# Six layer norms of a transformer block moved from ScalarE to GpSimd, and the written order of the engines' work drawn up anew

## The chip, the cores and the metric

The kernel runs on all 8 cores of one Trainium2 chip. Each core computes one batch entry of 1024 tokens by 256 features and exchanges nothing with the others. The metric is the device time in microseconds (us) of the slowest core. A profile shows one execution on the slowest of its cores. In the text PE is TensorE (PEld its weight load), DVE is VectorE, ACT is ScalarE, POOL is GpSimd, and SP is the engine that issues the DMAs.

## The reference, cut to what matters

```python
def attn(x):                                  # x: 8 x 1024 x 256, one batch entry per core
    xn = layernorm(x) * gamma + beta
    q, k, v = rope(heads(xn @ Wq + bq)), rope(heads(xn @ Wk + bk)), heads(xn @ Wv + bv)   # 16 heads of 16
    probs = softmax(causal(q @ k.T / 4))
    return x + heads_joined(probs @ v) @ Wo + bo
def ffn(x):
    prev = x shifted by one token (zeros first)
    xr, xk = mu_r * x + (1 - mu_r) * prev, mu_k * x + (1 - mu_k) * prev
    return sigmoid(xr @ W_r.T) * (square(relu(xk @ W_k.T)) @ W_v.T)
x = layernorm(x + attn(x))      # the first norm: (x - mean) / sqrt(var + eps), no gain
out = layernorm(x + ffn(x))     # the second norm
```

## The kernel before, in words

**Start.** The first layer norm, the projections of q, k and v and the rotation are made for both halves of 512 tokens. This part has a fixed order, and nothing of it is touched by the change except that it ends where the planned order begins.

**Attention.** There are 12 stages: the query tiles of 128 tokens 0 to 3, 4 to 5 and 6 to 7, each for four groups of 4 heads. A stage has a first pass ("max" steps: PE makes scores, L1299 with the causal mask at L1307, and DVE takes each row's maximum from PSUM, L932), a step that turns the maximum into an extra row of q (highest on DVE L943, split on POOL L785 to L789, mturn on PE L1363, mrow on DVE L952, then two DMAs), and a second pass ("weights" steps: PE makes the transposed scores at L1322, ACT takes their exponential from PSUM into `probs`, L1104). On diagonal units POOL zeroes what the mask excludes ("cut", L758). PE sums probabilities times values ("pv", L1382), and after a stage's last unit ACT copies the sum out ("osum", L1126), PE turns it (L1391), and DVE divides by the row sums (L962, L964). `probs` is a ring of 4 buffers. Scores of the two passes may be sent as a pair that runs on the upper and the lower rows of the PE array at once.

**Feed-forward.** The tokens are cut into five steps e = 0 to 4 of 2, 2, 2, 1 and 1 tiles of 128 tokens. Each is a chain: aturn (PE L1403), atT (ACT), oproj (PE L1182), y (DVE L975), moments1 (DVE L822, L827), rdev1 (POOL L676, L679), ln1, yturn (PE L1416), y1T (ACT L1141), dx (L811 on POOL for e under 3, L993 on DVE otherwise), xk (DVE L1003), kproj (PE L1425), xr (DVE L1003), relu and square (ACT L1148, L1153), rproj (PE), gate (ACT L1159), kv (PE), ff (DVE L1014), z (L794 on POOL for e under 3, else L1020 on DVE), moments2, rdev2, ln2, and the DMA out (L654). Steps 2, 3 and 4 use the buffers of steps 0, 1 and 1 again, and the chain of step 2 is planned only after step 0's output has been issued. With `EARLY = 3`, ln1 and ln2 of steps 0 to 2 run on ACT: two activations with scale `rdev` and bias `shift` (L1043), for which POOL first makes `shift` = -mean x rdev in two small instructions (L689, L692). Those of steps 3 and 4 run on DVE (L836).

**The order.** `attention_order()` is a planner that runs while the program is built. It keeps a clock and a free time for each engine, gives each step a cost in us, and picks the next PE step by a list of priorities that depends on what PE did last ("S" scores, "P" sums, "D" dense products and turns). In a list, 1 is a first-pass item, 2 a second-pass item, 12 a pair of both, T the turn of the maxima, P a sum and D a dense step; "!" adds a condition: for scores that DVE's or ACT's backlog is below `HUNGRY` (`STARVED` for single ones), for D that it has waited longer than `PATIENCE` us. The result, `STEPS`, is one list; every engine walks it and issues its own steps in that order, each behind the semaphores that its data need. So the costs set no time on the chip, only the order, and each engine's queue is strictly in order.

Of the kernel before, what the change touches and what calls it, by code (L numbers as in the profile page):

```python
# [8 lines left out]
ALU = mybir.AluOpType  # L9
# [5 lines left out]
P = 128  # L15
L, D = 1024, 256
# [53 lines left out]
START = 28.0  # L70

EARLY = 3
HUNGRY, STARVED, PATIENCE = 1.94, 1.05, 0.7
FIRST, LAST = ("split", "klow", "qlow"), ("x2",)
ORDER = {"S": ("12!", "T", "11!", "22!", "1!", "D!", "P", "12", "D", "2!"),
         "P": ("T", "12!", "11!", "1!", "22!", "D!", "2!", "12", "P", "D"),
         "D": ("12!", "11!", "22!", "2!", "1!", "P", "D!", "12", "D", "T")}


def packed(w):  # L80
# [40 lines left out]
def attention_order():  # L121
# [13 lines left out]

    def feed_forward(e):
        tiles = FEED[e][1] - FEED[e][0]
        wide = {"PE": 0.86, "ACT": 0.21, "DVE": 0.27, "POOL": 0.52}
        us = {k: v * tiles for k, v in wide.items()}
        early = e < EARLY  # L140
        return [
            (("aturn", e), "PE", 0.22 * tiles), (("atT", e), "ACT", us["ACT"] + 0.1), (("oproj", e), "PE", us["PE"]),
            (("y", e), "DVE", us["DVE"] + 0.1), (("moments1", e), "DVE", 0.5 * tiles), (("rdev1", e), "POOL", 1.4),
            (("ln1", e), *(("ACT", 0.45 * tiles) if early else ("DVE", 0.4 * tiles))),
            (("yturn", e), "PE", 0.22 * tiles), (("y1T", e), "ACT", us["ACT"] + 0.1),
            (("dx", e), *(("POOL", us["POOL"]) if early else ("DVE", us["DVE"] + 0.1))),
            (("xk", e), "DVE", 0.38 * tiles), (("kproj", e), "PE", us["PE"]), (("xr", e), "DVE", 0.38 * tiles),
            (("relu", e), "ACT", us["ACT"] + 0.1), (("square", e), "ACT", us["ACT"] + 0.1), (("rproj", e), "PE", us["PE"]),
            (("gate", e), "ACT", us["ACT"] + 0.1), (("kv", e), "PE", us["PE"]), (("ff", e), "DVE", us["DVE"] + 0.1),
            (("z", e), *(("POOL", us["POOL"]) if early else ("DVE", us["DVE"] + 0.1))),  # L150
            (("moments2", e), "DVE", 0.5 * tiles), (("rdev2", e), "POOL", 1.4),
            (("ln2", e), *(("ACT", 0.45 * tiles) if early else ("DVE", 0.4 * tiles))), (("out", e), "SP", 0.5)]

    def stage_maximum(n):
        return [(("highest", n), "DVE", 0.2)] * (STAGES[n][0] >= CT) + [
# [37 lines left out]
    for _ in range(200000):  # L193
# [68 lines left out]
        kind_mode = {"T": "D", "P": "P", "D": "D"}.get(pick, "S")  # L262
        at = max(now, issue)
        if kind_mode != mode:
            at = max(at, max(array) + 0.1)
        mode = kind_mode

        def stream(row, us):
# [15 lines left out]
        elif kind_mode == "S":  # L284
            for which in pick:
                if which == "1":
                    _, i = items[item]
                    t, half, heads, w, diagonal = ITEMS[n][i]
                    steps.append(("max", n, i))
                    end = stream(i % 2, len(heads) * (w + diagonal * 192) / 2400 + 0.005)  # L290
                    free["DVE"] = max(free["DVE"], end + 0.2) + len(heads) * w / 960 + 0.068
                    s1_read.append(free["DVE"] + 0.15)
                    item += 1
                    if item == len(items) or items[item][0] != n:
                        chains.append([free["DVE"] + 0.12, stage_maximum(n)])
                else:
                    U, heads = ENTRIES[entries[entry]]
                    steps.append(("weights", entries[entry]))
                    end = stream(entries[entry] % 2, len(heads) * WIDTH[U] / 2400 + 0.005)
                    free["ACT"] = max(free["ACT"], end + 0.2) + len(heads) * WIDTH[U] / 1200 + 0.05  # L300
                    s2_read.append(free["ACT"] + 0.17)
                    entry += 1
                    if entry == len(entries) or ENTRIES[entries[entry]][0] != U:
                        cut[U] = 1e9 if U in DIAGONAL else free["ACT"] + 0.2
                        if U in DIAGONAL:
                            chains.append([free["ACT"] + 0.13, [(("cut", U), "POOL", 0.6)]])
            if len(pick) == 2:
                partner[steps[-2]] = steps[-1]
        elif pick == "P":
            U, k = PIECES[piece]  # L310
            steps.append(("pv", U, k))
            end = stream(None, WIDTH[U] / (2 if WIDTH[U] > CH // 2 else 1) * 4 / 2400 + 0.027) + 0.2
            piece += 1
            probs_read.append(end)
            if U == LAST_UNIT[UNITS[U][0]] and piece == LAST_PIECE[U] + 1:
# [61 lines left out]
def program(nc, x, vectors, wq, wk, wv, bo, wo, wr, wkk, wvv, cos, sin, out):  # L377
    ctx = ExitStack()
    with ctx:
# [175 lines left out]
        def tiles_of(e):  # L555
            return FEED[e][1] - FEED[e][0]
# [14 lines left out]
        with nc.Block() as block:  # L571
# [88 lines left out]
            def _(pool):  # L660
# [23 lines left out]
                def normal_shift(norm, i, tiles, rdev_done):  # L684
# [7 lines left out]
                    pool.tensor_scalar(shift[:, n, 0:tiles], shift[:, n, 0:tiles], -1.0, 1.0, ALU.mult, ALU.mult)\  # L692
                        .then_inc(s_shift, 1)

                def late_low(n, c):

                    pool.wait_ge(s_high[n], 2 + c + 1)
                    pool.tensor_tensor(parts[n][:, 1, 1, c], rot[n][:, c, :], parts[n][:, 1, 0, c], ALU.subtract)\
                        .then_inc(s_low[n], 1)
# [50 lines left out]
                for step in STEPS:  # L750
# [8 lines left out]
                                           pattern=[[0, HG], [1, P]], channel_multiplier=-1).then_inc(s_cut, 1)  # L759
                    elif kind == "rdev1":  # L760
                        reciprocal_deviation(NORM1, step[1], tiles_of(step[1]), s_mv1, s_rdev1)
                        if step[1] < EARLY:
                            normal_shift(NORM1, step[1], tiles_of(step[1]), s_rdev1)
                    elif kind == "rdev2":
                        reciprocal_deviation(NORM2, step[1], tiles_of(step[1]), s_mv2, s_rdev2)
                        if step[1] < EARLY:
                            normal_shift(NORM2, step[1], tiles_of(step[1]), s_rdev2)
                    elif kind in ("klow", "qlow"):
                        late_low(kind[0], step[1])
                    elif kind == "split":  # L770
# [261 lines left out]
            def _(act):  # L1032
# [11 lines left out]
                                             scale=rdev[:, n, t:t + 1])  # L1044
                    ins.then_inc(done, 1)


                shifts_made, number_made = {}, 2
                for step in STEPS:
                    if step[0] in ("rdev1", "rdev2") and step[1] < EARLY:  # L1050
                        number_made += 2
                        shifts_made[step] = number_made

                def high(n, u):
                    sigma = 1.0 if u else scale[:, 0:1] if n == "q" else scale[:, 1:2]
                    act.wait_ge(s_scale, 1)
# [37 lines left out]
                for step in STEPS:  # L1094
                    kind = step[0]
                    if kind == "weights":
# [5 lines left out]
                        if U >= RING:  # L1102
# [1 line left out]
                        act.activation(probs[:, U % RING, heads[0]:heads[-1] + 1:2, 0:w],  # L1104
                                       banks[S2_BANKS[slot]][:, 0:w * len(heads)]
                                       .rearrange("p (h t) -> p h t", h=len(heads)), ACT.Exp).then_inc(s2_read[slot], 1)
                    elif kind == "ln1" and step[1] < EARLY:
                        e = step[1]
                        act.wait_ge(s_rdev1, e + 1)
                        if e in BEFORE:  # L1110
                            act.wait_ge(s_z, BEFORE[e] + 1)
                            act.wait_ge(*filled(("yturn", BEFORE[e])))
                        normalise(NORM1, e, tiled(y, e), tiled(y1, e), tiles_of(e), shifts_made["rdev1", e], s_y1)
                    elif kind == "ln2" and step[1] < EARLY:
                        e = step[1]
                        act.wait_ge(s_rdev2, e + 1)
                        if e in BEFORE:
                            act.wait_ge(s_out[BEFORE[e]], 16)
                        normalise(NORM2, e, tiled(z, e), tiled(zo, e), tiles_of(e), shifts_made["rdev2", e], s_zo)
                    elif kind == "osum":  # L1120
                        n = step[1]
                        w = (STAGES[n][1] - STAGES[n][0]) * P
# [357 lines left out]
```

## Time and profile before

| what | value |
|---|---|
| median of 3 runs | 203.12 us (202.52 to 203.34) |
| the profiled execution | 203.78 us, span 202.0 us on its slowest core |
| spans of the 8 cores | 198.3 to 202.0 us |
| PE busy | 185.7 us (92%) |
| DVE busy | 149.4 us (74%) |
| ACT busy | 114.8 us (57%) |
| POOL busy | 74.9 us (37%) |
| shares of the chain that ended last | PE 73%, DVE 13%, ACT 5%, issue 4%, DMA 2%, POOL 1% |

The span runs from the first to the last instruction of a core; the execution's time has 1.8 us more around it. PE's matmuls are pipelined and their ends are modelled, so a busy PE is not a PE at its peak. The chain is followed back from the last instruction, at each step to what released it.

### The profile page before, as it was taken

The page shows a single profiled execution, that of the slowest core. Times are in us where ns is not written, and L with a number is a line of the kernel's source. Part 1 is how long each engine was busy: PE and PEld are TensorE (multiplying, and loading weights), DVE is VectorE, ACT ScalarE, POOL GpSimd, SP SyncE. Part 2 cuts the span into 40 slices and gives each one's busy share as a digit, 9 for nine tenths or more (in the row PEclk, how much of TensorE's full clock was granted, in tenths as well). Part 3 has the DMA queues.
Part 4 walks back from the last instruction along what each step waited for, and adds up shares of the span by engine and source line. Part 5 has one row for each costly group of instructions (what it writes and reads, how often), then busy time and mean ns, then how long its engine had stood idle before and what let it go on. Part 6 is the DMA issues. An engine that isn't in the chain of part 4 may idle for free.

```text
span 202.0 us, 4871 instructions; the slowest of 8 cores (198.3 to 202.0 us)
## 1 busy us (share of the span) xinstructions
PE 185.7 (92%) x1738; PEld 106.7 (53%) x1738; DVE 149.4 (74%) x327; ACT 114.8 (57%) x244; POOL 74.9 (37%) x157
## 2 busy tenths in 40 slices
PE   6979999799999999989999999999999999799580
PEld 6944846455555444445465444455565553277560
DVE  0549999699989999998979989877953414137833
ACT  2244722500188688577873798858946598723340
POOL 3375920404143748743431441502103724202421
PEclk9999999999999999999999999999999999969979
DMA  5984655893323300000000000000000011000011
GB/s 123 226 250 112 203 155 105 199 269 111 80 84 90 78 2 4 4 2 2 4 3 3 0 5 0 4 1 3 5 3 0 3 55 52 0 3 0 0 52 52
DMA packets 12477, 11.85 MB, mean 59 GB/s; under 512 B 1733, under 2 KB 11942, under 8 KB 12454
## 3 DMA queue, kind: packets, MB, share of 16 engines
q1 hardware_dynamic: 12454, 11.55, 21.8%
q8 instruction: 14, 0.23, 0.5%
q14 instruction: 9, 0.07, 0.1%
HBM read 7.15 MB, written 4.26 MB: 56 GB/s over the span
## 4 chain that ended last, share of the span: by engine, by line
PE 73%; DVE 13%; ACT 5%; issue 4%; DMA 2%; POOL 1%; POOLq 0%; SPq 0%; ACTq 0%; DVEq 0%
PE bank L1382 18%; PE bank L1182 14%; PE bank L1299 10%; PE bank L1322 9%; DVE mx L932 8%; PE bank L1174 7%; PE bank L1425 4%; PE bank L1391 3%; ACT probs L1104 3%; DMA x_sb<-in_x 2%; PE bank L1307 2%; DVE stats L822 1%; PE bank L1403 1%; ACT osum L1126 1%; PE bank L1334 1%
## 5 line engine op out<-in xcount | busy, mean ns | idle before, releaser
L1104 ACT ACTIVATE probs<-bank 128x512 f32<-128x512 f32 (+2 forms) x160 | 79.3, 562 | 42.7 <-PE bank L1322 42.1
L932 DVE TENSOR_REDUCE mx<-bank 128x1 f32<-128x512 f32 (+3 forms) x160 | 91.9, 629 | 12.6 <-PE bank L1299 6.0
L1299 PE MATMUL bank<-k_stack,q_stack 48*128 48x512 f16 (+3 forms) x192 | 49.0, 328 | 2.2 <-ACT v_padded L1063 1.3
L1382 PE MATMUL bank<-probs,v_padded 128*32 128x256 f32 (+2 forms) x640 | 46.4, 369 | 1.1 <-ACT osum L1126 0.5
L1322 PE MATMUL bank<-q_stack,k_stack 50*128 50x256 f16 (+3 forms) x288 | 45.2, 273 | 0.3
L758 POOL TENSOR_SCALAR_AFFINE_SELECT probs<-probs 128x512 f32<-128x512 f32 x32 | 20.3, 637 | 46.8 <-ACT probs L1104 45.6
L1299 PEld LDWEIGHTS bank<-k_stack,q_stack 48*128 48x128 f16 x192 | 14.7, 93 | 27.8 <-issue 18.1
L1307 PE MATMUL bank<-mask 64*128 64x128 f16 (+2 forms) x192 | 24.8, 215 | 0.0
L1322 PEld LDWEIGHTS bank<-q_stack,k_stack 50*128 50x128 f16 x288 | 16.3, 94 | 11.8 <-issue 8.9
L1382 PEld LDWEIGHTS bank<-probs,v_padded 128*32 128x32 f32 x640 | 13.2, 108 | 14.9 <-issue 11.3
L1307 PEld LDWEIGHTS bank<-mask 64*128 64x128 f16 x192 | 16.6, 95 | 5.0
L1334 PE MATMUL bank<-k_stack,q_stack 48*128 48x512 f16 x70 | 17.5, 379 | 0.0
L1425 PE MATMUL bank<-xk,w_kk 128*128 128x256 f32 (+1 forms) x40 | 9.8, 396 | 2.4 <-DVE xk L1003 2.1
L676 POOL TENSOR_SCALAR vare<-mv 128x2 f32<-128x2 f32 (+2 forms) x12 | 2.3, 192 | 25.2 <-DVE mv L827 25.0
L1198 PE MATMUL bank<-ident 128*128 128x128 f32 x56 | 8.9, 338 | 1.6 <-POOL ident L703 1.6
L1198 PEld LDWEIGHTS bank<-ident 128*128 128x128 f32 x56 | 8.6, 180 | 1.6 <-POOL ident L703 1.6
L1425 PEld LDWEIGHTS bank<-xk,w_kk 128*128 128x128 f32 x40 | 7.3, 218 | 4.1 <-DVE xk L1003 2.5
L975 DVE TENSOR_TENSOR y<-x_sb,bank 128x512 f32<-128x512 f32 (+1 forms) x5 | 2.9, 577 | 8.5 <-PE bank L1182 8.5
L679 POOL TENSOR_TENSOR rdev<-vare,exponent 128x2 f32<-128x2 f32 (+2 forms) x12 | 8.6, 713 | 1.0
L1182 PE MATMUL bank<-w_r,xr 128*128 128x256 f32 x32 | 8.8, 418 | 0.0
L1182 PE MATMUL bank<-w_vv,ka 128*128 128x256 f32 x32 | 8.8, 417 | 0.0
L1063 ACT ACTIVATE v_padded<-bank 128x256 f32<-128x256 f32 x8 | 3.1, 382 | 9.8 <-PE bank L1182 9.8
(123 smaller groups left out, 242.3 us busy)
## 6 DMA issues: line engine op xcount, KB each, us to landing
k_stack<-k_parts SPq DMA_DIRECT2D x16, 96.0 KB, 2.5
q_stack<-q_parts SPq DMA_DIRECT2D x16, 96.0 KB, 3.6
k_parts<-parts_k SPq DMA_DIRECT2D x4, 256.0 KB, 4.3
q_parts<-parts_q SPq DMA_DIRECT2D x4, 256.0 KB, 4.0
out<-zo SPq DMA_DIRECT2D x3, 256.0 KB, 2.2
x_sb<-in_x SPq DMA_DIRECT2D x2, 256.0 KB, 4.0
x_sb<-in_x SPq DMA_DIRECT2D x1, 512.0 KB, 8.1
cos_sb<-in_cos SPq DMA_DIRECT2D x2, 256.0 KB, 7.3
```

Of the source, the lines that this page charges most:

```text
L758: pool.affine_select(out=tile, in_=tile, compare_op=ALU.is_ge, fill=0.0, base=0, pattern=[[0, HG], [1, P]], channel_multiplier=-1).then_in ...
L932: dve.tensor_reduce(mx[:, n % 2, half, at:at + 2 * tiles * (number - 1) + 1:2 * tiles], bank[:, 0:number * w].rearrange("p (h w) -> p h w" ...
L1104: act.activation(probs[:, U % RING, heads[0]:heads[-1] + 1:2, 0:w], banks[S2_BANKS[slot]][:, 0:w * len(heads)] .rearrange("p (h t) -> p h ...
L1174: ins = pe.matmul(bank[:, :], w_sb[n][:, k, c * P:(c + 1) * P], xnT[:, u, k, :], start=(k == 0), stop=(k == KC - 1))
L1182: ins = pe.matmul(bank[:, t * D:(t + 1) * D], src[:, k, t * P:(t + 1) * P], w_sb[w][:, k, :], start=(k == 0), stop=(k == KC - 1))
L1198: pe.transpose(banks[S2_BANKS[2]][:, 0:P], ident[:, :], ident[:, :])
L1299: ins = pe.matmul(banks[S1_BANKS[slot]][:, k * w:(k + 1) * w], q_st[base:base + STACK, pair, t * P:(t + 1) * P], k_st[base:base + STACK, p ...
L1307: ins = pe.matmul(area[:, :, w - P + j * HALF:w], mask[base:base + HALF, 0, j, :], mask[base:base + HALF, 1, j, j * HALF:].unsqueeze(1) .t ...
L1322: ins = pe.matmul(banks[S2_BANKS[slot]][:, k * w:(k + 1) * w], k_st[base:base + STACK + SHIFT, pair, j * P:(j + 1) * P], q_st[base:base + ...
L1334: pe.matmul(banks[bank][:, :], q_st[base:base + STACK, 0, 0:P], k_st[base:base + STACK, 0, 0:CH], start=True, stop=True, skip_group_check= ...
L1382: ins = pe.matmul(banks[ACC][VW * h:VW * (h + 1), o + part * w:o + (part + 1) * w], v_pad[:, j, g * HG + h, :], probs[:, U % RING, h, part ...
L1425: ins = pe.matmul(bank[:, m * width(e):(m + 1) * width(e)], w_sb["kk"][:, k, m * P:(m + 1) * P], turned(xk, e)[:, k, :], start=(k == 0), s ...
```

## The change

Three things are done. The ln1 and ln2 of steps 0, 1 and 2 are taken off ACT and given to POOL, as two `tensor_scalar` instructions each (subtract the mean, multiply by rdev), and POOL no longer makes `shift` for them. In the planner PE's costs are raised (a score by 0.017 us, a sum by 0.025 us, a dense product of a tile from 0.86 to 0.88 us, a change of kind by 0.005 us), the costs of rdev and of the norms are set to POOL's, and the priorities and their three thresholds are other ones. As a result the order of the steps is another one. The waits of each norm on other engines are the same as before, issued by POOL.

```diff
-HUNGRY, STARVED, PATIENCE = 1.94, 1.05, 0.7
+HUNGRY, STARVED, PATIENCE = 2.39, 1.12, 6.5
-ORDER = {"S": ("12!", "T", "11!", "22!", "1!", "D!", "P", "12", "D", "2!"),
-         "P": ("T", "12!", "11!", "1!", "22!", "D!", "2!", "12", "P", "D"),
-         "D": ("12!", "11!", "22!", "2!", "1!", "P", "D!", "12", "D", "T")}
+ORDER = {"S": ("T", "12!", "11!", "1!", "12", "D!", "22!", "P", "2!", "D"),
+         "P": ("12", "T", "11!", "12!", "22!", "1!", "D", "2!", "P", "D!"),
+         "D": ("T", "12!", "22!", "P", "D!", "1!", "12", "11!", "2!", "D")}
...
-        wide = {"PE": 0.86, "ACT": 0.21, "DVE": 0.27, "POOL": 0.52}
+        wide = {"PE": 0.88, "ACT": 0.21, "DVE": 0.27, "POOL": 0.52}
-            (("y", e), "DVE", us["DVE"] + 0.1), (("moments1", e), "DVE", 0.5 * tiles), (("rdev1", e), "POOL", 1.4),
-            (("ln1", e), *(("ACT", 0.45 * tiles) if early else ("DVE", 0.4 * tiles))),
+            (("y", e), "DVE", us["DVE"] + 0.1), (("moments1", e), "DVE", 0.5 * tiles), (("rdev1", e), "POOL", 0.9),
+            (("ln1", e), *(("POOL", 0.42 * tiles) if early else ("DVE", 0.4 * tiles))),
...
-            (("moments2", e), "DVE", 0.5 * tiles), (("rdev2", e), "POOL", 1.4),
-            (("ln2", e), *(("ACT", 0.45 * tiles) if early else ("DVE", 0.4 * tiles))), (("out", e), "SP", 0.5)]
+            (("moments2", e), "DVE", 0.5 * tiles), (("rdev2", e), "POOL", 0.9),
+            (("ln2", e), *(("POOL", 0.42 * tiles) if early else ("DVE", 0.4 * tiles))), (("out", e), "SP", 0.5)]
...
-            at = max(at, max(array) + 0.1)
+            at = max(at, max(array) + 0.105)
...
-                    end = stream(i % 2, len(heads) * (w + diagonal * 192) / 2400 + 0.005)
+                    end = stream(i % 2, len(heads) * (w + diagonal * 192) / 2400 + 0.022)
...
-                    end = stream(entries[entry] % 2, len(heads) * WIDTH[U] / 2400 + 0.005)
+                    end = stream(entries[entry] % 2, len(heads) * WIDTH[U] / 2400 + 0.022)
...
-            end = stream(None, WIDTH[U] / (2 if WIDTH[U] > CH // 2 else 1) * 4 / 2400 + 0.027) + 0.2
+            end = stream(None, WIDTH[U] / (2 if WIDTH[U] > CH // 2 else 1) * 4 / 2400 + 0.052) + 0.2
...
+                def normalise(norm, i, src, dst, tiles, rdev_done, done):
+                    n = norm + i
+                    pool.wait_ge(rdev_done, i + 1)
+                    for t in range(tiles):
+                        ins = pool.tensor_scalar(dst[:, t, :], src[:, t, :], mv[:, n, t, 0:1], rdev[:, n, t:t + 1],
+                                                 ALU.subtract, ALU.mult)
+                    ins.then_inc(done, 1)
...
-                        if step[1] < EARLY:
-                            normal_shift(NORM1, step[1], tiles_of(step[1]), s_rdev1)
+                    elif kind == "ln1" and step[1] < EARLY:
+                        e = step[1]
+                        if e in BEFORE:
+                            pool.wait_ge(s_z, BEFORE[e] + 1)
+                            pool.wait_ge(*filled(("yturn", BEFORE[e])))
+                        normalise(NORM1, e, tiled(y, e), tiled(y1, e), tiles_of(e), s_rdev1, s_y1)
...
-                        if step[1] < EARLY:
-                            normal_shift(NORM2, step[1], tiles_of(step[1]), s_rdev2)
+                    elif kind == "ln2" and step[1] < EARLY:
+                        e = step[1]
+                        if e in BEFORE:
+                            pool.wait_ge(s_out[BEFORE[e]], 16)
+                        normalise(NORM2, e, tiled(z, e), tiled(zo, e), tiles_of(e), s_rdev2, s_zo)
```

ACT's two branches for ln1 and ln2 (L1107 to L1119) and its table `shifts_made` are taken out.

## Rows read from the trace of the kernel before

**Rows 1.** Windows: stretch, its length, each engine's busy us (instructions), granted clock, DMA.

```profile
38.00:74.00 36.00, 35.11 (x413) 18.77 (x413) 33.99 (x68) 16.89 (x38) 14.71 (x27) 1.00 0.44 114
74.00:152.00 78.00, 76.53 (x881) 39.51 (x878) 68.33 (x147) 57.33 (x120) 27.70 (x58) 1.00 0.01 3
161.00:175.00 14.00, 13.44 (x152) 6.09 (x144) 3.19 (x11) 13.41 (x29) 4.17 (x11) 1.00 0.11 39
175.00:202.00 27.00, 17.94 (x81) 14.07 (x74) 14.01 (x39) 6.79 (x16) 6.74 (x14) 0.86 0.06 20
```

**Rows 2.** Waits, whole kernel: engine, line, releaser: us in total, times, longest.

```profile
PEld bank L1299 <- DVE mx L932: 7.4, 24, 0.4
PE bank L1425 <- DVE xk L1003: 2.1, 1, 2.1
```

**Rows 3.** The chain that ended last, 169 to 182 us: start, us, what.

```profile
172.05 0.45 ACT y L1043
...
172.86 1.61 ACT probs L1104 x3
174.47 0.14 issue
174.61 0.67 PE bank L1382 x8
...
177.65 3.57 PE bank L1425 x8
```

**Rows 4.** Timeline of ACT: start, us, engine, line, tiles, idle before.

```profile
161.07 1.10 ACT L1043 ACTIVATE zo<-z,shift,rdev 128x256 f32<-128x256 f32 x2
164.92 1.14 ACT L1043 ACTIVATE zo<-z,shift,rdev 128x256 f32<-128x256 f32 x2
171.88 1.13 ACT L1043 ACTIVATE y<-y,shift,rdev 128x256 f32<-128x256 f32 x2
```

**Rows 5.** Timeline of POOL.

```profile
158.79 0.71 POOL L679 TENSOR_TENSOR rdev<-vare,exponent 128x2 f32<-128x2 f32 x1
...
169.26 0.71 POOL L679 TENSOR_TENSOR rdev<-vare,exponent 128x2 f32<-128x2 f32 x1
170.04 0.20 POOL L689 TENSOR_TENSOR shift<-mv,rdev 128x2 f32<-128x2 f32 x1
170.32 0.19 POOL L692 TENSOR_SCALAR shift<-shift 128x2 f32<-128x2 f32 x1
170.47 0.64 POOL L758 TENSOR_SCALAR_AFFINE_SELECT probs<-probs 128x512 f32<-128x512 f32 x1
175.04 1.04 POOL L811 TENSOR_TENSOR dx<-y1T 128x512 f32<-128x512 f32 x1 [3.93 <-ACT y1T L1141]
```

**Rows 6.** Groups by shape: count, busy us, mean ns of one, idle before.

```profile
L1043 ACT ACTIVATE y<-y,shift,rdev 128x256 f32<-128x256 f32 x6 | 3.3, 615 | 0.0
L748 POOL TENSOR_SCALAR w_vv<-w_vv 128x512 f32<-128x512 f32 x1 | 0.9, 906 | 0.0
L803 POOL TENSOR_TENSOR x_sb<-x_sb,bias 128x256 f32<-128x256 f32 x2 | 1.4, 725 | 0.2
L692 POOL TENSOR_SCALAR shift<-shift 128x2 f32<-128x2 f32 x6 | 1.1, 191 | 0.5
```

**Rows 7.** Timeline of PE, DVE, POOL and SP about the feed-forward step 2.

```profile
162.42 0.66 PE L1403 MATMUL bank<-ident,oattn 128*128 128x128 f32 x4
171.25 0.86 PE L1382 MATMUL bank<-probs,v_padded 128*32 128x128 f32 x16 [0.23 <-POOL probs L758]
177.01 0.64 PE L1403 MATMUL bank<-ident,oattn 128*128 128x128 f32 x4 [0.83 <-DVE oattn L964]
187.73 1.41 POOL L794 TENSOR_TENSOR z<-z,y 128x512 f32<-128x512 f32 x1 [2.55 <-DVE z L1014]
187.94 1.61 DVE L1003 SCALAR_TENSOR_TENSOR xr<-dx,col,y1T 128x128 f32<-128x128 f32 x2
190.94 0.58 DVE L1003 SCALAR_TENSOR_TENSOR xr<-dx,col,y1T 128x128 f32<-128x128 f32 x2
```

**Rows 8.** One line's instructions: duration ns min/median/max, first and last start.

```profile
L943 DVE TENSOR_TENSOR mhigh<-mx x8: 154/158/606, 74.1 to 152.7; 128x8 f32<-128x8 f32 x8
```

**Rows 9.** Cores: span, mean granted clock; and one PE line of core 5's timeline.

```profile
core 5: 199.0 us, clock 1.000
core 6: 202.0 us, clock 0.982
177.84 1.99 PE L1425 MATMUL bank<-xk,w_kk 128*128 128x256 f32 x8
```

More of the change, by code:

```diff
@@ L1045, in normalise @@
                     ins.then_inc(done, 1)
[L1048 to L1052, printed above, removed]
                 def high(n, u):
@@ L1106, in _ @@
                                        .rearrange("p (h t) -> p h t", h=len(heads)), ACT.Exp).then_inc(s2_read[slot], 1)
[L1107 to L1119, printed above, removed]
                     elif kind == "osum":
```

## The prediction

> **What bounds the kernel now.** I read the page's shares first, then the windows of the planned part, the waits, the chain of its end, and last the timelines of ACT and POOL there. The windows [rows 1] show three regimes. From 38 to 152 us DVE is busy 102.3 of 114 us (33.99 + 68.33) while PE, whose ends are modelled, shows 111.6: the first pass is held by DVE's maxima and PE's streams together, and PE's weight loads wait 7.4 us for DVE to free a bank [rows 2]. From 161 to 175 us ACT is busy 13.4 of 14 and DVE 3.2: the exponentials and PE set the pace. From 175 to 202 us no engine is full; this is the serial chain of the last feed-forward steps, with steps 2, 3 and 4 all in it. In the chain of waits the reader is to see that about 172 us the path goes through ACT's ln1 of step 2, then through three exponentials and the last sum, and that from 177.65 us it goes through step 2's kproj [rows 3].
>
> **What is removed.** Twelve ACT activations of 615 ns leave; ACT issues a pair in 1.10 to 1.14 us [rows 4, 6], so about 6.7 us of ACT go. Where ACT isn't last this is worth nothing: both ln1 of steps 0 and 1 lie before 152 us, where DVE is last, and ln2 of step 2 stands in the tail, with only its output behind it. The two ln2 at 161.07 and 164.92 us stand in the stretch that ACT fills, but the chain until 169 us goes through PE, so I count 0 for them (bounds: 0 and the whole 2.24 us). The ln1 of step 2 at 171.88 us [rows 4] does stand on the path: the next exponentials begin at 172.86, so its going moves them up by 172.86 - 171.88 = 0.98 us. Late next is the sum before them on PE, which has its own scores ready. Taken: -1.0 us (bounds 0 and -1.13). POOL also loses twelve instructions of 0.19 us, in pairs that hold it from 170.04 to 170.51 us [rows 5, 6].
>
> **What is added to POOL.** Twelve tensor_scalar of 128x256. The trace has none of that size on POOL. The nearest is the tensor_scalar of 128x512 with 906 ns; with the 191 ns of a tiny one as the fixed part, half the elements give 0.19 + (0.906 - 0.191)/2 = 0.55 us; the other side is the two-operand 128x256 of 725 ns [rows 6]. Bounds 0.45 (half of 906) to 0.73; I take 0.53, as the operation is the same one, so a pair is 1.05 us against ACT's 1.1. In all POOL gains 6.4 us, loses 2.3 and stays near 79 of 202: never full. What matters is what is queued behind a pair. At the last diagonal unit the cut starts at 170.47 us right behind the shift, and PE waited 0.23 us for it [rows 5, 7]. With ln1 ahead of the cut it starts at 169.97 + 1.05 = 171.0, 0.55 us later, and that goes to PE's sum; with the cut ahead it starts up to 0.5 earlier. Bounds -0.2 to +0.6, taken +0.2 us.
>
> **Step 2 becomes ready earlier.** Its y1 was complete at 171.88 + 1.13 = 173.01; from the rdev's end at 169.97 POOL has it at 171.0, or 171.7 behind the cut [rows 4, 5]. So yturn, y1T, dx (now at 175.04) and xk can be 1.3 to 2.0 us earlier, and kproj can fill the hole that PE has between its last sum (ending 175.28) and the aturn at 177.01 [rows 3, 7] in place of standing behind it and ahead of step 4's oproj. At the high clock a kproj of step 2 is 1.99 us wide [rows 9]. If the order puts it ahead of the turn of the last sums, it delays that turn by what doesn't fit. Bounds 0 to -1.7; I take -0.5 us.
>
> **The new order.** By itself it moves no work: PE's and DVE's instructions are the same in number and size. In the first pass it can gain at most what DVE is idle, 11.7 us of 114 [rows 1], of which the 7.4 us of bank waits are the other way round (PE waits because DVE is full). A planner whose PE is dearer overlaps less on paper than before and can send dense products at better moments; PATIENCE at 6.5 us lets them wait longer, and that pushes steps 0 and 1, and step 2 behind them, to the end. From nearest rows I bound it by -1.5 and +3 and take -0.2.
>
> **The sum.** Against the profiled execution (203.78 us, span 202.0): -1.0 + 0.2 - 0.5 - 0.2 = -1.5, so 202.3 us. That execution is 0.66 above the median of the runs, 203.12; the same difference gives 201.6 us.
>
> **A rule against the change.** DVE's xr of 128x128 took 1.61 us as a pair at 187.94 us, while POOL's z ran from 187.73 to 189.14, and 0.58 us at 190.94 with POOL free; mhigh took 606 ns once against 154 to 158 [rows 7, 8]. So a POOL operation on SBUF can hold a DVE operation until it ends. The Trainium skill, page "SBUF — State Buffer", section "Who interferes with whom", states that VectorE and GpSimd share a pair of ports as an exclusive lock, kept for the whole instruction, which a VectorE operation with two SBUF inputs needs against a GpSimd one that reads SBUF. By that rule, the trace agrees, and six new pairs are six new holders.
>
> **Rivals.** (a) *More than that*: on the slowest core kproj of step 2 took 3.57 us where core 5 shows 1.99, and the granted clock of the tail is 0.86 [rows 1, 3, 9]; at the low level of 1.2 GHz a dense step is twice as long. If PE has no hole before it, the fall doesn't come there: 1.6 us more, hence about 200.0 on this core, but other cores are between; 200.2 us. Against it: such falls come on two or so cores each time, in another hole. (b) *No change*: the last exponentials aren't the limit once ACT is relieved, since a sum needs scores, exponential and cut, and the hole before the aturn is only filled by what was hidden anyway: -0.2 us, 202.9. For it: PE is last in nearly all of the chain from 108 to 169 us, and its work is unchanged. (c) *Slower, step 2 comes late*: its chain starts only behind step 0's output, and its aturn is at 162.42 us [rows 7]. It has the 1.3 to 2.0 us gained plus the 2.3 us hole as slack. Once the longer patience for dense steps makes it later by over 4 us, its oproj too falls behind the end of attention: one dense step of 2.0 us, 3.6 at the low clock, ahead of the last two steps' own: +1.9 on the median, 205.0 us. For it: PATIENCE is nine times as long; against: after a sum the new list takes D ahead of further sums. (d) *Slower, the ports*: POOL pairs of 1.05 us meet DVE's xk, xr or mhigh with two SBUF inputs. One meeting costs up to 1.03 us (1.61 - 0.58) [rows 7]; in the first pass, where DVE is last, two such meetings more than undo the gain of 1.5, and three give 203.12 - 1.5 + 3.1 = 204.7 us. Against it: DVE's operations there are nearly all maxima, which read PSUM and come in constant times, and mhigh, xk and xr are some 5 us of it.
>
> **Chances.** What this kernel's measurement can tell from no change is 0.5%, 1.0 us. Forecast, 201.6 us (its own range 200.9 to 202.1): 0.34. (a) 0.14, (b) 0.27, (c) 0.15, (d) 0.10, of which 0.02 stays within 1.0 us. So faster 0.34 + 0.14 = 0.48, same 0.27 + 0.02 = 0.29, slower 0.15 + 0.08 = 0.23. The range 199.6 to 204.8 takes in the likeliest value with the bounds of its terms (-1.13 - 0.2 - 1.7 - 0.5 from the median is 199.6) and reaches to (c) and (d); left out are the worse halves of these and a larger gain of the order, together under 0.2.
>
> **What would show it.** Right: no activation of y or zo on ACT; POOL's pair at 1.0 to 1.1 us; ACT's exponentials back to back about 170 us; the last osum at 174 to 174.5 us in place of 175.3; kproj of step 2 begins within 1 us of it or before. Wrong: POOL's instruction outside 0.45 to 0.73 us; osum of the last stage not earlier; step 2's aturn after 165 us, with its oproj behind the last sum (c); DVE operations of two SBUF inputs over twice their median while POOL normalises (d). If the end of the first pass, at 152.6 us, moves by over 1.5 us either way, the order decided and my sum missed its largest term.

## The result and the profile after

The changed kernel takes 207.45 us (median of 4 runs, 207.18 to 207.50) beside 202.82 us for the kernel before on the same chip: a ratio of 1.0209 (95% interval 1.0181 to 1.0236). It is slower by 4.2 us by the ratio and by 4.6 us by the medians, where 1.5 us of gain was forecast, and it lies outside the range of 199.6 to 204.8 us. The profiled execution has a span of 205.7 us on its slowest core.

The windows answer to [rows 1]: stretch, length, busy us of PE, PEld, DVE, ACT and POOL, granted clock, DMA.

```profile
38.00:74.00 36.00, 35.41 (x417) 18.56 (x416) 34.33 (x69) 18.05 (x40) 15.49 (x30) 1.00 0.39 109
74.00:152.00 78.00, 77.56 (x906) 39.42 (x905) 68.51 (x148) 56.87 (x119) 32.21 (x60) 1.00 0.01 3
161.00:175.00 14.00, 10.55 (x93) 5.03 (x90) 2.56 (x10) 6.98 (x16) 7.86 (x11) 0.88 0.12 39
168.00:171.30 3.30, 3.30 (x14) 2.35 (x12) 0.00 (x0) 0.00 (x0) 0.00 (x0) 0.63 0.04 12
```

Up to 152 us PE, DVE and ACT are busy nearly as before (POOL has 32.2 us in place of 27.7 in the second stretch). From 161 to 175 us ACT went from 13.4 to 7.0 us busy and PE from 13.4 to 10.6, and the granted clock from 1.00 to 0.88: both engines stood still for part of it. The last line is the product behind PE's hole, of which more below. The groups by shape say what filled POOL (count, busy us, mean ns of one, idle before):

```profile
L699 POOL TENSOR_SCALAR y<-y,mv,rdev 128x256 f32<-128x256 f32 x6 | 7.3, 1227 | 0.4 <-POOL rdev L679 0.2
L699 POOL TENSOR_SCALAR zo<-z,mv,rdev 128x256 f32<-128x256 f32 x6 | 7.3, 1225 | 0.3 <-POOL rdev L679 0.2
```

One norm instruction takes 1.23 us. The prediction had 0.53 with an upper bound of 0.73 [rows 6]; the plan had 0.42. POOL's timeline then shows the queue, and PE's the hole that it makes:

```profile
160.32 2.44 POOL L699 TENSOR_SCALAR zo<-z,mv,rdev 128x256 f32<-128x256 f32 x2
...
163.12 0.73 POOL L679 TENSOR_TENSOR rdev<-vare,exponent 128x2 f32<-128x2 f32 x1
163.96 2.43 POOL L699 TENSOR_SCALAR zo<-z,mv,rdev 128x256 f32<-128x256 f32 x2
166.34 1.24 POOL L766 TENSOR_SCALAR_AFFINE_SELECT probs<-probs 128x512 f32<-128x512 f32 x2
167.14 1.08 PE L1377 MATMUL bank<-probs,v_padded 128*32 128x256 f32 x8 [3.31 <-POOL probs L766]
168.15 3.12 PE L1177 MATMUL bank<-w_o,atT 128*128 128x256 f32 x8
```

The reader is to see, from top to bottom: ln2 of step 0, rdev and ln2 of step 1, and only then two cuts, back to back, which had both been waiting. PE waits 3.31 us for them. Behind the hole the granted clock is 0.63 from 168.0 to 171.3 us, so part of that stretch ran at the low level of 1.2 GHz, and step 2's oproj takes 3.12 us there. Before the change the same product had no hole ahead of it:

```profile
165.11 1.99 PE L1182 MATMUL bank<-w_o,atT 128*128 128x256 f32 x8
```

A second hole follows at step 2's y1, which ended at 171.88 + 1.13 = 173.0 us before [rows 4] and now at 176.8:

```profile
174.36 2.44 POOL L699 TENSOR_SCALAR y<-y,mv,rdev 128x256 f32<-128x256 f32 x2 [0.20 <-POOL rdev L679]
176.85 0.74 PE L1411 MATMUL bank<-ident,y 128*128 128x128 f32 x4 [1.72 <-POOL y L699]
```

The last osum starts at 179.5 us in the changed kernel and at 175.3 before, each on its slowest core.

**Where the time is, by stage.** The table is made from each core's first and last maximum on DVE, its last osum on ACT and its span, as means over the 8 cores in us. It sets the kernels side by side without what the start differs by. Every row but the first two is one of the experiments below.

| kernel | first maximum at | maxima, first to last | last maximum to last osum | last osum to end | ratio to before |
|---|---|---|---|---|---|
| before | 38.4 | 113.7 | 23.4 | 24.4 | 1 |
| after | 37.0 | 111.0 | 30.8 | 24.2 | 1.0209 |
| order_only | 37.1 | 111.2 | 25.0 | 22.9 | 0.9804 |
| order_again | 37.9 | 111.2 | 25.0 | 22.9 | 0.9842 |
| norms_only | 37.8 | 114.5 | 23.0 | 24.1 | 1.0001 |
| cheap_norms | 37.5 | 110.7 | 23.8 | 23.0 | 0.9738 |
| deferred | 39.2 | 110.9 | 26.2 | 23.5 | 0.9974 |
| multadd | 39.1 | 110.7 | 27.4 | 23.0 | 0.9900 |
| true_cost | 39.2 | 111.6 | 24.7 | 26.7 | 0.9992 |
| order_dve | 39.2 | 111.2 | 23.6 | 23.2 | 0.9751 |
| step2_dve | 37.5 | 111.2 | 23.6 | 23.1 | 0.9757 |
| costs_only | 38.2 | 115.3 | 27.6 | 23.4 | 1.0195 |
| lists_only | 38.0 | 116.2 | 23.7 | 26.8 | 1.0211 |

The changed kernel is 2.7 us quicker through the maxima and 7.4 us slower between the last maximum and the last osum. Ratios, not times, are compared between groups of runs, since the kernel before took 203.35, 205.47 and 203.55 us in the three groups below. A ratio is estimated from the executions in the chip's faster state and differs by up to 0.2% from the quotient of the two medians.

### The profile page after: what moved, and what is told of

It is laid out like the page before. It is cut to its first block, busy times and chain, and to the rows that moved or that the text cites. A ratio compares the mean times of both kernels' runs of the same rounds, so it can differ in the third digit from the quotient of the medians.

```text
span 205.7 us, 4858 instructions; the slowest of 8 cores (201.2 to 205.7 us)
## 1 busy us (share of the span) xinstructions
PE 187.2 (91%) x1740; PEld 106.6 (52%) x1740; DVE 148.8 (72%) x327; ACT 110.3 (54%) x232; POOL 87.3 (42%) x157
## 4 chain that ended last, share of the span: by engine, by line
PE 66%; DVE 15%; POOL 9%; issue 4%; DMA 2%; ACT 2%; POOLq 0%; SPq 0%; DVEq 0%; ACTq 0%
PE bank L1377 17%; PE bank L1177 11%; PE bank L1294 10%; DVE mx L947 9%; PE bank L1169 7%; PE bank L1317 7%; PE bank L1420 4%; POOL zo L699 3%; POOL rdev L679 2%; PE bank L1386 2%; PE bank L1302 2%; DMA x_sb<-in_x 2%; DVE stats L837 2%; POOL z L809 1%; PE bank L1411 1%
## 5 line engine op out<-in xcount | busy, mean ns | idle before, releaser
L1377 PE MATMUL bank<-probs,v_padded 128*32 128x256 f32 (+2 forms) x640 | 48.7, 378 | 3.7 <-POOL probs L766 3.3
L1294 PE MATMUL bank<-k_stack,q_stack 48*128 48x512 f16 (+3 forms) x192 | 49.5, 328 | 1.1 <-DVE mx L947 0.6
L1317 PE MATMUL bank<-q_stack,k_stack 50*128 50x256 f16 (+3 forms) x288 | 45.9, 273 | 0.0
L1294 PEld LDWEIGHTS bank<-k_stack,q_stack 48*128 48x128 f16 x192 | 15.3, 93 | 30.0 <-issue 17.4
L1302 PE MATMUL bank<-mask 64*128 64x128 f16 (+1 forms) x192 | 25.6, 215 | 0.0
L977 DVE RECIPROCAL orec<-bank 128x8 f32<-128x8 f32 (+1 forms) x12 | 2.6, 217 | 10.4 <-PE bank L1386 10.4
L1177 PE MATMUL bank<-w_o,atT 128*128 128x256 f32 x32 | 9.9, 463 | 0.0
L1177 PEld LDWEIGHTS bank<-w_o,atT 128*128 128x128 f32 x32 | 7.4, 240 | 2.8 <-issue 1.0
L1177 PE MATMUL bank<-w_r,xr 128*128 128x256 f32 x32 | 7.9, 389 | 0.6 <-DVE xr L1018 0.6
```

The costliest lines, as they stand in the source:

```text
L1177: ins = pe.matmul(bank[:, t * D:(t + 1) * D], src[:, k, t * P:(t + 1) * P], w_sb[w][:, k, :], start=(k == 0), stop=(k == KC - 1))
L1294: ins = pe.matmul(banks[S1_BANKS[slot]][:, k * w:(k + 1) * w], q_st[base:base + STACK, pair, t * P:(t + 1) * P], k_st[base:base + STACK, p ...
L1302: ins = pe.matmul(area[:, :, w - P + j * HALF:w], mask[base:base + HALF, 0, j, :], mask[base:base + HALF, 1, j, j * HALF:].unsqueeze(1) .t ...
L1317: ins = pe.matmul(banks[S2_BANKS[slot]][:, k * w:(k + 1) * w], k_st[base:base + STACK + SHIFT, pair, j * P:(j + 1) * P], q_st[base:base + ...
L1377: ins = pe.matmul(banks[ACC][VW * h:VW * (h + 1), o + part * w:o + (part + 1) * w], v_pad[:, j, g * HG + h, :], probs[:, U % RING, h, part ...
```

## The experiments

### The two halves apart: order_only and norms_only

`order_only` is the kernel before with the new costs, priorities and thresholds, norms on ACT; `norms_only` is the changed kernel with the old ones.

```diff
 # order_only, against before: the planner's part of the change, and
-s_z and s_zo counted by POOL or ACT and by DVE
+s_z, s_zo for steps 0 to 2; s_zlate, s_zolate for steps 3 and 4
 # norms_only, against after:
-HUNGRY, STARVED, PATIENCE = 2.39, 1.12, 6.5   (and the new lists and costs)
+HUNGRY, STARVED, PATIENCE = 1.94, 1.05, 0.7   (and the old ones)
```

> The new order of steps with the norms of steps 0 to 2 left on ACT, as before; z and zo of the last two steps count on semaphores of their own. Theory A (POOL's norm instruction takes 1.23 us, and in POOL's queue the cuts and step 2's y1 stand behind the pairs): the 3.3 us wait of PE for a cut is gone, and the time falls from 207.4 to 202.0 to 203.8. Theory B (the new order by itself, dense steps later, costs the time): 206 or more. Theory C (POOL holds DVE through the shared ports): as A, since the pairs are gone, but DVE's two-input operations then fall back to their medians.

Measured: 199.40 us, ratio 0.9804 (0.9775 to 0.9832).

> The old order of steps with the norms of steps 0 to 2 on POOL. Theory A: with pairs of 2.44 us in the old order, ln2 of step 0 ends at about 162.0, z of step 1 at 163.2, ln2 of step 1 at about 168, so that the cut that began at 167.2 begins 1 to 1.5 us later, and ln1 of step 2 or the last cut behind it another 2 us later: 205 to 207 us. Theory B: within 1 us of before, 202 to 204. Theory C: slower as well, but by DVE operations with two SBUF inputs that take over twice their median, and not by PE waiting for a cut.

Measured: 203.60 us, ratio 1.0001 (0.9978 to 1.0024).

Neither half is slower. The order alone gains 2.0%, more than any theory had; the norms alone cost nothing that the interval of 0.23% shows; together they lose 2.1%. Theory B falls by order_only, and Theory A's number for norms_only misses (205 to 207 were expected; 202 to 204 was Theory B's). POOL's timeline of norms_only says why the same 2.44 us pairs cost so little there:

```profile
166.63 2.43 POOL L699 TENSOR_SCALAR zo<-z,mv,rdev 128x256 f32<-128x256 f32 x2
169.01 0.65 POOL L766 TENSOR_SCALAR_AFFINE_SELECT probs<-probs 128x512 f32<-128x512 f32 x1
...
171.60 0.64 POOL L766 TENSOR_SCALAR_AFFINE_SELECT probs<-probs 128x512 f32<-128x512 f32 x1
172.23 2.44 POOL L699 TENSOR_SCALAR y<-y,mv,rdev 128x256 f32<-128x256 f32 x2
```

In the old order one cut, not two, stands behind ln2 of step 1, and the last cut stands ahead of step 2's y1. Between the last maximum and the end PE waits for neither. Its one wait for a cut is earlier, behind ln1 of step 1, and the maxima take 114.5 us in place of 113.7:

```profile
120.79 0.64 PE L1377 MATMUL bank<-probs,v_padded 128*32 128x256 f32 x8 [1.05 <-POOL probs L766]
```

So the loss of the changed kernel needs both the long instruction and the order that puts the last cuts behind it.

### The instruction's length: cheap_norms and forms

```diff
 # cheap_norms (leaves the normalisation of steps 0 to 2 out)
-ins = pool.tensor_scalar(dst[:, t, :], src[:, t, :], mv[...], rdev[...], ALU.subtract, ALU.mult)
+ins = pool.tensor_scalar(dst[:, t, :], src[:, t, :], 0.125, 1.0, ALU.mult, ALU.mult)
```

> The changed kernel with each of POOL's twelve norm instructions replaced by one with two constants (times 0.125, times 1) on the same tiles, which leaves the normalisation of steps 0 to 2 out; queue, waits and order are the same. If the instruction takes the 0.55 us that the prediction worked out, Theory A says that the time falls to 201.5 to 203.0, as the prediction's other terms have it; Theory B: 206 or more; Theory C: about half of the loss stays, 204.5 to 206, since the instructions still read SBUF.

Measured: 198.16 us, ratio 0.9738 (0.9703 to 0.9772); an instruction takes 406 ns. With the same order, queue and waits, 4.7% of the time goes with the length of twelve instructions. Theory C's number (204.5 to 206 us) falls: nothing of the loss stays though these still read SBUF. A shorter instruction would also hold the ports for less time, so this run alone doesn't clear them; that norms_only has all twelve long ones at a ratio of 1.0001 does more. And DVE's instructions with two inputs are hardly held longer than before (duration in ns, min/median/max; before, and then the changed kernel; mhigh before is in [rows 8]):

```profile
L1003 DVE SCALAR_TENSOR_TENSOR xr<-dx,col,y1T x10: 322/477/1351, 134.5 to 191.2; 128x256 f32<-128x256 f32 x6, 128x128 f32<-128x128 f32 x4
L1018 DVE SCALAR_TENSOR_TENSOR xr<-dx,col,y1T x10: 339/476/1368, 130.7 to 196.1; 128x256 f32<-128x256 f32 x6, 128x128 f32<-128x128 f32 x4
L958 DVE TENSOR_TENSOR mhigh<-mx x8: 144/156/544, 73.0 to 149.4; 128x8 f32<-128x8 f32 x8
```

> The changed kernel with 16 instructions added on POOL after the last output, each waiting for the one before it: tensor_scalar on 128x256 with two per-partition operands (subtract, multiply), the same as multiply, add, with one such operand first or second, with two constants, the first and the constant form on 128x512, and a tensor_tensor of 128x256 with a broadcast operand. Time longer by 14 to 18 us. Theory A1 (a per-partition operand makes POOL's instruction dearer): 1.23 us with two, about 0.9 with one, 0.5 to 0.6 with constants. Theory A2 (subtract then multiply is what costs): multiply, add takes 0.55, both subtract forms more. Theory A3 (the width of a tensor_scalar's row sets it): all 128x256 forms take 1.2.

Measured: POOL's groups by shape in that kernel, each form twice:

```profile
L836 POOL TENSOR_SCALAR squares<-x_sb,mv,rdev 128x256 f32<-128x256 f32 x2 | 2.4, 1222 | 2.6 <-issue 2.5
L838 POOL TENSOR_SCALAR squares<-x_sb,mv 128x256 f32<-128x256 f32 x2 | 2.3, 1138 | 0.2
L837 POOL TENSOR_SCALAR squares<-x_sb,rdev,mv 128x256 f32<-128x256 f32 x2 | 1.1, 554 | 0.2
L839 POOL TENSOR_SCALAR squares<-x_sb,rdev 128x256 f32<-128x256 f32 x2 | 1.0, 482 | 0.2
L840 POOL TENSOR_SCALAR squares<-x_sb 128x256 f32<-128x256 f32 x2 | 0.8, 406 | 0.2
L841 POOL TENSOR_SCALAR zo<-x_sb,mv,rdev 128x512 f32<-128x512 f32 x2 | 4.1, 2072 | 0.2
L842 POOL TENSOR_SCALAR zo<-x_sb 128x512 f32<-128x512 f32 x2 | 1.2, 617 | 0.2
L843 POOL TENSOR_TENSOR squares<-x_sb,mv 128x256 f32<-128x256 f32 x2 | 1.2, 613 | 0.2
```

L836 is subtract, multiply with two per-partition operands; L838 is subtract with one and a constant; L837 is multiply, add with two; L839 multiplies by a constant and one operand; L840 has two constants; L841 and L842 are the first and the constant form at 128x512; L843 is a tensor_tensor that subtracts a broadcast column. Theory A2 stands: a tensor_scalar that begins with subtract takes 1.14 to 1.22 us, multiply then add 0.55 with the same two operands. The tensor_tensor subtracts in 0.61, so it is not every subtraction that is dear on POOL. A1 has a small part (0.41, 0.48, 0.55 for none, one, two), A3 none. From 256 to 512 elements subtract adds 0.85 us and the constant form 0.21. Whether a subtract in second place costs the same wasn't run. The whole kernel took 221.93 us (one run) against 207.45; these 14.5 us are within the 14 to 18 expected.

### The place in POOL's queue: deferred

```diff
+pool_steps = list(STEPS)
+at = pool_steps.index(("ln2", 1))
+cuts = [i for i, s in enumerate(pool_steps) if i > at and s[0] == "cut"][:2]
+pool_steps.insert(cuts[1] + 1, ("ln2", 1))
+del pool_steps[at]
```

> The changed kernel with one step moved in POOL's queue alone: ln2 of step 1 is issued behind the next two cuts in place of ahead of them. All instructions and their lengths stay. Theory A (what costs is that the last stages' cuts stand behind two pairs of 2.44 us): PE's 3.3 us wait for a cut goes, and with it the low clock behind that hole; the wait for step 2's y1 stays: 202.5 to 204.5 us. Theory D (POOL's load costs wherever it stands, by ports or by what it delays later): 206 or more.

Measured: 204.55 us, ratio 0.9974 (0.9934 to 1.0014), against 1.0209 for the changed kernel: one step further down in one engine's queue, no instruction shorter, and 2.3% is back. By the ratio that is 0.9974 x 203 = 202.5 us, in Theory A's range. PE's waits in that run:

```profile
PE bank L1416 <- POOL y L699: 1.7, 1, 1.7
...
PE bank L1382 <- POOL probs L771: 0.8, 1, 0.8
```

The wait for the cut is 0.8 us and not 3.3, the one for step 2's y1 is unchanged. By the table the stretch to the last osum falls from 30.8 to 26.2 us, and the granted clock from 161 to 175 us is 0.98 where it was 0.88. Theory D falls, and Theory A's mechanism is shown for the larger part: 4.6 of the 7.0 us that separate the changed kernel (30.8) from cheap_norms (23.8) in that stretch go with the place of one step. The other 2.4 us go only with the instruction's length; PE's waits of 1.7 us for y1 and 0.8 us for the cut are of that size.

### The same norm by multiply and add: multadd

```diff
-ins = pool.tensor_scalar(dst, src, mv[...], rdev[...], ALU.subtract, ALU.mult)
+normal_shift(norm, i, tiles, rdev_done)     # shift = -mean * rdev, two small instructions
+ins = pool.tensor_scalar(dst, src, rdev[...], shift[...], ALU.mult, ALU.add)
```

> The changed kernel with POOL's norm written as a multiplication by rdev and an addition of shift, shift = -mean x rdev made by POOL's two small instructions as before the change. By the 0.55 us of that form at the end of the queue a pair is 1.1 us and the two small ones 0.5, so 1.6 us in place of 2.44. Theory A (the length of the instruction is the cause): within 1.5 us of the run with constants, 198.2 to 199.7 us. Theory D (any two-operand norm on POOL that reads mean and deviation stalls it): 204 or more.

Measured: 203.02 us, ratio 0.9900 (0.9861 to 0.9938). A pair takes 1.10 us, as the forms said, but the time isn't within 1.5 us of the run with constants: that one stands at 0.9738, 3.3 us lower, so Theory A's number misses. POOL's timeline, and PE's waits, show the rest:

```profile
162.94 1.10 POOL L700 TENSOR_SCALAR zo<-z,rdev,shift 128x256 f32<-128x256 f32 x2
...
165.77 1.10 POOL L700 TENSOR_SCALAR zo<-z,rdev,shift 128x256 f32<-128x256 f32 x2
166.82 1.23 POOL L767 TENSOR_SCALAR_AFFINE_SELECT probs<-probs 128x512 f32<-128x512 f32 x2
```

```profile
PE bank L1378 <- POOL probs L767: 1.7, 1, 1.7
PE bank L1412 <- POOL y L700: 0.9, 1, 0.9
```

Both cuts are still behind the pair; a 1.7 us norm (0.6 of it the small instructions and the gaps between them) is enough for a hole of 1.7 us, and the granted clock from 161 to 175 us was 0.88, as in the changed kernel. With the right form the change is 1.0% faster than before, and still behind the order with norms on ACT.

### The plan told the true cost: true_cost

```diff
-("POOL", 0.42 * tiles)
+("POOL", 1.24 * tiles)
```

> The changed kernel planned with 1.24 us per tile for POOL's norms in place of 0.42, so the planner knows what they take; the instructions are the same. z and zo of the last two steps count on semaphores of their own. Theory A says that the order can hide most of it, since POOL is busy 42% in all: 200 to 203 us. Theory G (the norms' length is on the chain of steps 0, 1 and 2 whatever the order, since each waits for the one before): 204 or more.

Measured: 205.08 us, ratio 0.9992 (0.9953 to 1.0031), in a group where before took 205.47. By its ratio it lies where Theory A had it (0.9992 x 203 = 202.8) and under G's 204. PE no longer waits for a cut, and the stretch to the last osum is 24.7 us; the tail is 26.7 against 24.2 in the changed kernel and 22.9 in order_only, so part of the price is moved there, as G says. The two can't be told apart further by this run.

### The order's two parts: costs_only and lists_only

```diff
 # costs_only, against before: PE's and the norms' costs of the change; lists and thresholds old
 # lists_only, against before: HUNGRY, STARVED, PATIENCE and ORDER of the change; costs old
```

> The kernel before, its norms on ACT, planned with the new costs but the old priorities and thresholds; z and zo of the last two steps count on semaphores of their own. The plan sends 115 pairs of first-pass and second-pass scores where before had 112 and the whole new order 122, changes PE's kind of work 213 times (203 and 201), and has step 2's oproj behind 64 of the 80 sums (72 and 74). Theory P (more pairs leave PE fewer separate streams, and the first pass ends sooner): a gain of a third or less of the whole order's 2.0%, 0 to -0.7% of before. Theory Q (step 2 brought forward shortens the tail): -1.5 to -2.5%.

Measured: 207.32 us, ratio 1.0195 (1.0155 to 1.0234).

> The kernel before, its norms on ACT, planned with the old costs but the new priorities and thresholds; semaphores as in the last one. The plan has 107 pairs, 208 changes of kind, and step 2's oproj behind 72 of 80 sums. Theory P: not faster than before, 0 to +1.5%. Theory Q: within 0.5% of before. Theory R (the priorities, which let dense steps wait, are what gained 2.0%): -1.5 to -2.0%.

Measured: 207.71 us, ratio 1.0211 (1.0170 to 1.0251). In its profiled execution core 7 began its maxima 3.6 to 4.9 us behind the others; its tail, 27.6 us, lies with theirs, 26.1 to 27.6.

Each part alone loses 2%, where the whole gains 2%. All three theories fall: pairs (P), since costs_only sends more of them than before and is slower; step 2's place (Q), since costs_only has it 8 sums earlier and is slower; the priorities as such (R). By the table the whole order passes the maxima in 111.2 us and the parts in 115.3 and 116.2. The rest of their loss lies in different places. costs_only has 27.6 us between the last maximum and the last osum, where its plan has put step 2's kproj and rproj, and a tail only 1.0 us shorter than before. lists_only has a tail of 26.8 us against 22.9, and PE's timeline there (core 0) shows one thing in it, which the prediction had named as a danger: step 2's kproj is issued ahead of the turn of the last sums and holds it up.

```profile
176.67 1.99 PE L1426 MATMUL bank<-xk,w_kk 128*128 128x256 f32 x8 [0.34 <-DVE xk L1004]
178.50 0.38 PE L1392 MATMUL bank<-ident,osum 128*128 128x128 f32 x2
```

In the whole order the maxima's gain shows as DVE waiting less for PE's scores (38 to 152 us: before, then order_only):

```profile
DVE mx L932 <- PE bank L1299: 6.0, 8, 1.2
DVE mx L933 <- PE bank L1300: 3.4, 4, 1.7
```

Lists and costs fit each other or don't; which decision of the planner carries the gain is open.

### A better place for the norms: order_dve, order_again and step2_dve

```diff
 # order_dve, against order_only: ln1 of step 2 and ln2 of steps 0 to 2 on DVE
-elif kind == "ln2" and step[1] >= EARLY:      # in DVE's walk
+elif kind == "ln2":
-elif kind == "ln1" and step[1] >= EARLY:
+elif kind == "ln1" and step[1] >= 2:
 # step2_dve, against order_dve: dx and z of step 2 on DVE too
-elif kind == "z" and step[1] >= EARLY:        # and the same for dx
+elif kind == "z" and step[1] >= 2:
```

> The new order, ln1 of steps 0 and 1 on ACT as before, and ln1 of step 2 and ln2 of steps 0 to 2 on DVE, which is busy 3.4 of 14 us in that stretch. ACT loses 4.5 us in a stretch where it is busy 11.7 of 14. If ACT is still last there (Theory E), the time falls below the 199.4 of the new order alone to 197.5 to 198.7; if PE and the chain of step 2 are (Theory F), it stays at 199.0 to 199.8.

Measured: 200.10 us, ratio 0.9751 (0.9700 to 0.9801), in the group where before took 205.47. By the ratio that is 0.9751 x 203 = 197.9 us, in Theory E's range. Its stretch to the last osum is 23.6 us against the 25.0 of the order alone: the relief of ACT (and of y1) is worth 1.4 us there, as Theory E has it. The intervals of the two ratios overlap, so by the times alone the gain over order_only isn't shown.

> The new order with all norms on ACT again, the same program as order_only, to stand beside the next one on the same chip: 0.978 to 0.983 of before.

Measured: 200.29 us, ratio 0.9842 (0.9796 to 0.9888), a little above the 0.978 to 0.983 expected. So the order alone gains 1.6% here and 2.0% in its first run.

> The new order, with ln1 of step 2 and ln2 of steps 0 to 2 on DVE as in order_dve, and step 2's dx and z on DVE too, so that nothing of POOL reads SBUF while DVE makes xr of steps 3 and 4. In the tail of the new order a pair of xr beside POOL's z took over 1 us more than alone, on the path. Theory C (the ports cost there): 0.7 to 1.5 us below order_again, 0.970 to 0.976 of before. If ACT's relief and the ports are both off the path: within 0.5 us of order_again.

Measured: 198.49 us, ratio 0.9757 (0.9695 to 0.9819), 1.8 us below order_again beside it on the same chip. The xr of steps 3 and 4 and z of step 2, first in the new order alone (z on POOL) and then with z on DVE:

```profile
185.55 2.15 DVE L1004 SCALAR_TENSOR_TENSOR xr<-dx,col,y1T 128x128 f32<-128x128 f32 x4
185.71 1.31 POOL L795 TENSOR_TENSOR z<-z,y 128x512 f32<-128x512 f32 x1 [3.65 <-DVE z L1015]
```

```profile
185.15 0.69 DVE L1019 TENSOR_TENSOR z<-z,y 128x512 f32<-128x512 f32 x1
185.76 1.13 DVE L1002 SCALAR_TENSOR_TENSOR xr<-dx,col,y1T 128x128 f32<-128x128 f32 x4
```

Four xr take 1.13 us in place of 2.15: the block by POOL is real and costs 1.0 us, but DVE now spends 0.69 on z itself, and order_dve has the same ratio without this. The slowest of its times (199.08 us) lies just under the fastest of order_again (199.16), but the intervals of the ratios overlap, so a gain over order_again is likely and not shown; that it comes from the ports isn't shown either, and order_dve's ratio speaks for the norms' place. Both kernels beat before and after.

## Why the prediction was wrong

- **What bounds the kernel**: held in the main. With the order kept, moving the norms to POOL changes the maxima's stretch little (113.7 to 114.5 us in the old order, 111.2 to 111.0 in the new one), and it acts behind them.
- **Removed, -1.0 us**: held, where POOL's instruction is short. Twelve ACT instructions less with a short one on POOL bring the stretch to the last osum from 25.0 (order_only) to 23.8 us (cheap_norms), 1.2 us, in which an earlier y1 has its part. But ACT was relieved in the changed kernel too and merely stood idle.
- **Added to POOL, 0.53 us an instruction**: this is the step that failed. It measured 1.23, outside my bounds of 0.45 to 0.73. I took the nearest tensor_scalar [rows 6], which multiplies by two constants, and wrote that "the operation is the same one". It has another arithmetic, and on POOL that decides: a tensor_scalar that begins with subtract takes over twice what multiply, add takes. That multiply, add came to the 0.55 of the working is luck: the row it came from (two constants, 906 ns) is 0.29 us longer than the same form in the forms run (617 ns), which is open, and two per-partition operands add 0.15 us. A bound from both sides needed a row with a subtract and a scalar, which the trace didn't have, and the upper end should have said so.
- **Queued behind it, +0.2 us**: I named the right victim, the cut, and looked at one of them, behind ln1 of step 2, in the old order. The loss came from two cuts behind ln2 of step 1: 3.3 us of waiting, and the low clock behind it. With the second hole, of 1.7 us at y1, the stretch to the last osum is 30.8 against 25.0 us in the same order without the pairs: +5.8 us, where the bound was +0.6.
- **Step 2 earlier, -0.5 us**: wrong in sign for the same reason. y1 ended at 176.8 us, not at 171.0. With the short instruction (cheap_norms) y1 does end at 171.0, but the hole that the term counted on stays empty: kproj begins at 175.16 us, 2.3 us behind the last osum and behind the aturn, as before the change. In both plans it stands behind the turn of the last sums.
- **The order, -0.2 us within -1.5 and +3**: the size was wrong. Alone it gained 3.2 to 4.0 us (1.6 to 2.0%), beyond the bound. As means over the cores the maxima's stretch fell by 2.5 us and the tail by 1.5, while the stretch between them rose by 1.6. The time is that of the slowest core, and there the tail counts for more: before, cores 2 and 6 have tails of 26.5 and 26.7 us with a kproj of 3.15 and 3.63 us, and in order_only all eight have 22.9 to 23.1 with a kproj of 1.99. By the prediction's own sign (the end of the first pass moves by over 1.5 us) the sum had missed its largest term in the changed kernel too, whose maxima's stretch is 2.7 us shorter.
- **The range**: its lower end is called the sum of the terms' bounds but takes -0.5 for the order, whose bound was -1.5. With that it would be 198.6 us, and order_only's 199.4 would lie inside.
- **Rivals**: (a), the high clock in the tail, came with the new order in order_only, though PE's hole before the aturn was still there (0.8 us of waiting); why the clock held is open. (c), step 2 late, did happen in part as a result (its oproj came at 168.15 us and not 165.1), but behind the cuts' hole and not through PATIENCE: order_only has the same threshold, starts its oproj at 165.14 us and is faster. (d), the ports, is not the cause: mhigh's longest was 544 ns after and 606 before, xr's 1368 and 1351. The Trainium skill ("SBUF — State Buffer", "Who interferes with whom") states that a VectorE instruction with two SBUF inputs contends with a GpSimd instruction that reads SBUF. The xr rows under step2_dve agree, 2.15 us beside POOL's z and 1.13 without it; it just isn't what the twelve pairs cost. The mechanism that won, two cuts queued behind a pair of long instructions, wasn't among the rivals.

Without its term for the order the sum is -1.0 + 0.2 - 0.5 = -1.3 us, and norms_only, which leaves the order as it was, measured 0 within 0.5 us. So the sum misses there too; the new order then turned the long instruction from harmless to costly.

## What to carry to other kernels

Price a moved instruction by a row with the same engine and the same arithmetic (here a subtract was over twice as dear as a multiply and add), not only the same opcode and shape, and time one such instruction alone before planning an order around it. When work moves to an engine that is idle on average, look at what is queued behind it there: here moving one step behind two 0.64 us cuts was worth 2.3% of the kernel. Don't expect the parts of an order to add up: here the costs alone and the lists alone each lost 2%, and together they gained 1.6 to 2.0%.

## What the runs showed of the hardware

- On POOL a tensor_scalar of 128x256 that begins with subtract takes 1.14 to 1.23 us, multiply then add 0.55, two constants multiplied 0.41; a tensor_tensor that subtracts takes 0.61. DVE does the same subtract, multiply in 0.41 us.
- A hole of 3.3 us in PE's work was followed by a granted clock of 0.63 from 168.0 to 171.3 us and by a product of 3.12 us that took 1.99 at 1.00.
- DVE's four xr of 128x128 take 1.13 us, and 2.15 us beside POOL's z.
